# A one-core decoder layer: tables' tiles in pairs and comparisons in quarters, and scales spread along rows by transposes

### What is the reference?

```python
# quantised linear layer, twice for each of the 4 batch entries
x_q = clip(round(xs / x_scale), -127, 127)      # x_scale, w_scale: one number a row
w_q = clip(round(ws / w_scale), -127, 127)
out = x_q @ w_q.T * x_scale * w_scale.T         # w_scale.T: a scale for each column of out

# mixture of experts: E = 8 experts, A = 64 atoms, NS = 2048 positions, H = 256
deltas = softmax(expert_atom_weights) @ atoms            # (8, 64) @ (64, 2048)
weighted = deltas * sigmoid(importance)                  # (8, 2048)
rows, cols = mask_idx // H, mask_idx % H                 # 2048 positions, some twice
contrib = segment_sum((xt[:, cols] * vals).T, rows)      # vals: weighted, mixed by the routing
out = xt @ W.T + contrib.T
```

### What does the change do?

The importance and the atoms are loaded folded: columns 0 to 1023 in the first rows, columns 1024 to 2047 in as many rows below. One transpose then turns two tiles of importance at once, and one matmul with a block-diagonal mix (128 x 16) makes two tiles of deltas, so 8 transposes and 8 matmuls stand in place of 16 and 16; the tables' tiles then lie in pairs, and `turn_of` says where. VectorE makes a second copy of the mix and one copy more out of PSUM. `same`, `earlier` and `dup` are made in four parts of 512 columns instead of two of 1024, at places of their own, and the last step of the place computation gets a place of its own. The scatters begin three places earlier, as do the loads of the table; the wall's halves begin one place earlier, and the sums are read two places later. In the quantised step the diagonal and the ones are gone: a transpose reads one column of scales 128 times (a broadcast with stride 0), which gives the row in all partitions.

```diff
@@ -82,6 +82,11 @@
...
     return sum(who(x) == who(c) for x in range(c + 1))
+def turn_of(t):
+    return t % (NS_TILES // 2) * 2 + t // (NS_TILES // 2)
@@ -128,9 +133,10 @@
...
 WT_AT = [100, 108]
-SCATTER_AT = 57
-RAW_AT = 150
-WALL_AT = 161
+SAME_AT, EARLIER_AT, DUP_AT, PLACE_AT = (21, 22, 27, 28), (33, 39, 41, 46), (35, 40, 45, 51), (52, 53)
+SCATTER_AT = 54
+RAW_AT = 147
+WALL_AT = 160
@@ -151,7 +157,7 @@
...
-        ident, ones = sb("ident", [P, P]), sb("ones", [P, P])
+        ident = sb("ident", [P, P])
@@ -180,7 +186,7 @@
...
         dw_rows, dw_t = sb("dw_rows", [P, TB, INNER]), sb("dw_t", [P, D])
-        diag, row = sb("diag", [P, TB, P]), sb("row", [P, S])
+        row = sb("row", [P, S])
@@ -215,7 +221,8 @@
...
         atoms_imp = tenant(1, "atoms_imp", [P, NS])
-        atoms_sb, imp_sb = atoms_imp[0:ATOMS, :], atoms_imp[96:96 + EXPERTS, :]
+        atoms_sb, imp_sb = atoms_imp[:, 0:NS // 2], atoms_imp[0:2 * EXPERTS, NS // 2:]
@@ -226,8 +233,9 @@
...
         halves = tenant(1, "halves", [P, NS_TILES, 2 * EXPERTS], F32R)
-        mix = tenant(1, "mix", [P, ATOMS])[0:EXPERTS, :]
-        mix_t = tenant(1, "mix_t", [P, EXPERTS])[0:ATOMS, :]
+        mix_twice = tenant(1, "mix_twice", [P, 2 * ATOMS])[0:EXPERTS, :]
+        mix = mix_twice[:, 0:ATOMS]
+        mix_t = tenant(1, "mix_t", [P, 2 * EXPERTS])
@@ -351,7 +359,7 @@
...
             sem(n) for n in ("rows_turned", "inv_made", "rounded", "clipped", "q_turned", "q_t_made"))
-        diag_made, row_spread, row_made = sem("diag_made"), sem("row_spread"), sem("row_made")
+        row_spread, row_made = sem("row_spread"), sem("row_made")
@@ -361,7 +369,7 @@
...
         dve_step, pool_step = sem("dve_step"), sem("pool_step")
-        CONSTS = 8
+        CONSTS = 7
@@ -488,7 +496,9 @@
...
                                pattern=[[-1, P]], channel_multiplier=BLK).then_inc(blocks_made, 1)
-            pool.dma_start(imp_sb, a["L0_ffn_importance"]).then_inc(imp_in, 16)
+            for half in range(2):
+                pool.dma_start(imp_sb[half * EXPERTS:(half + 1) * EXPERTS, :],
+                               a["L0_ffn_importance"][:, half * NS // 2:(half + 1) * NS // 2]).then_inc(imp_in, 16)
@@ -499,7 +509,7 @@
...
                                pattern=[[-1, P]], channel_multiplier=1).then_inc(masks, 1)
-            pool.memset(ones[:, :], 1.0).then_inc(consts, 1)
+            pool.memset(mix_t[:, :], 0.0).then_inc(masks, 1)
@@ -535,7 +545,7 @@
...
                     out=table, out_offset=bass.IndirectOffsetOnAxis(ap=place[:, t:t + 1], axis=0),
-                    in_=summed[:, t * EXPERTS:(t + 1) * EXPERTS], in_offset=None,
+                    in_=summed[:, turn_of(t) * EXPERTS:(turn_of(t) + 1) * EXPERTS], in_offset=None,
@@ -660,7 +670,9 @@
...
                 if n == 1:
-                    pool.dma_start(atoms_sb, a["L0_ffn_atoms"]).then_inc(atoms_in, 16)
+                    for half in range(2):
+                        pool.dma_start(atoms_sb[half * ATOMS:(half + 1) * ATOMS, :],
+                                       a["L0_ffn_atoms"][:, half * NS // 2:(half + 1) * NS // 2]).then_inc(atoms_in, 16)
@@ -849,10 +861,13 @@
...
             def spread(g, second):
-                pe.wait_ge(diag_made, 2 * g + second + 1)
+                pe.wait_ge(inv_made, 3 * g + 2 * second + 1)
...
                 for j in range(TB):
-                    last = pe.matmul(bank_w(g)[:, j * P:(j + 1) * P], ones[:, :], diag[:, j, :], start=True, stop=True)
+                    at = 2 * second + j
+                    last = pe.transpose(bank_w(g)[:, j * P:(j + 1) * P], q_scale[:, at:at + 1].broadcast_to([P, P]),
+                                        ident[:, :])
@@ -947,32 +962,30 @@
...
                       .then_inc(idx_turned, 1)
-                    pe.wait_ge(imp_in, 16)
-                    pe.wait_ge(idx_turned, 1)
-                    for t in range(NS_TILES):
-                        last = pe.transpose(link_ps[:, P + t * EXPERTS:P + (t + 1) * EXPERTS],
-                                            imp_sb[:, t * P:(t + 1) * P], ident[96:96 + EXPERTS, 96:96 + EXPERTS])
+                    pe.wait_ge(imp_in, 32)
+                    for t in range(NS_TILES // 2):
+                        at = P + 2 * t * EXPERTS
+                        last = pe.transpose(link_ps[:, at:at + 2 * EXPERTS], imp_sb[:, t * P:(t + 1) * P],
+                                            ident[0:2 * EXPERTS, 0:2 * EXPERTS])
...
                     pe.wait_ge(gates_exp, 1)
-                    pe.transpose(link_ps[0:ATOMS, 0:EXPERTS], mix, ident[0:EXPERTS, 0:EXPERTS]).then_inc(mix_turned, 1)
-                for part8 in range(8):
-                    if s == ATOMS_MM + part8:
-                        if part8 == 0:
-                            pe.wait_ge(atoms_in, 16)
+                    pe.transpose(link_ps[:, 0:EXPERTS], mix_twice, ident[0:EXPERTS, 0:EXPERTS]).then_inc(mix_turned, 1)
+                for t in range(NS_TILES // 2):
+                    if s == ATOMS_MM + t:
+                        if t == 0:
+                            pe.wait_ge(atoms_in, 32)
                             pe.wait_ge(mix_read, 1)
-                        for t in range(2 * part8, 2 * part8 + 2):
-                            last = pe.matmul(link_ps[:, t * EXPERTS:(t + 1) * EXPERTS], atoms_sb[:, t * P:(t + 1) * P],
-                                             mix_t, start=True, stop=True)
-                        last.then_inc(deltas_made, 1)
-                    if s == SAME_MM + part8:
-                        if part8 == 0:
+                        pe.matmul(link_ps[:, 2 * t * EXPERTS:2 * (t + 1) * EXPERTS], atoms_sb[:, t * P:(t + 1) * P],
+                                  mix_t[:, :], start=True, stop=True).then_inc(deltas_made, 1)
+                    if s == SAME_MM + t:
+                        if t == 0:
                             pe.wait_ge(scaled_made, 1)
-                        for t in range(2 * part8, 2 * part8 + 2):
-                            last = pe.matmul(link_ps[:, 2 * t * EXPERTS:2 * (t + 1) * EXPERTS], same[:, t, :],
-                                             halves[:, t, :], start=True, stop=True)
+                        for tile in (2 * t, 2 * t + 1):
+                            at = turn_of(tile)
+                            last = pe.matmul(link_ps[:, 2 * at * EXPERTS:2 * (at + 1) * EXPERTS], same[:, tile, :],
+                                             halves[:, at, :], start=True, stop=True)
@@ -1441,13 +1454,6 @@
...
                 dve.reciprocal(q_inv[:, cols], q_scale[:, cols]).then_inc(inv_made, 1)
-                if which != 1:
-                    dve.wait_ge(inv_made, 3 * g + which + 1)
-                    at = which
-                    dve.tensor_tensor(diag[:, :, :], ident[:, :].unsqueeze(1).broadcast_to([P, TB, P]),
-                                      q_scale[:, at:at + TB].unsqueeze(2).broadcast_to([P, TB, P]), ALU.mult)\
-                       .then_inc(diag_made, 1)
@@ -1529,10 +1535,13 @@
...
                     then(dve.reciprocal(mix_s[:, 2:3], mix_s[:, 1:2]))
+                    then(dve.tensor_scalar(mix_twice[:, ATOMS:], mix, mix_s[:, 2:3], None, ALU.mult))
...
                     dve.wait_ge(mix_turned, 1)
-                    dve.tensor_copy(mix_t, link_ps[0:ATOMS, 0:EXPERTS]).then_inc(mix_read, 1)
+                    dve.wait_ge(masks, 4)
+                    dve.tensor_copy(mix_t[0:ATOMS, 0:EXPERTS], link_ps[0:ATOMS, 0:EXPERTS])
+                    dve.tensor_copy(mix_t[ATOMS:, EXPERTS:], link_ps[ATOMS:, 0:EXPERTS]).then_inc(mix_read, 1)
@@ -1540,13 +1549,18 @@
...
                     then(dve.reciprocal(gates[:, :], gates[:, :]))
-                for half, at in ((0, ATOMS_MM), (1, ATOMS_MM + 3)):
-                    if s == at:
-                        tiles = slice(half * 8, half * 8 + 8)
+                for part4 in range(4):
+                    tiles = slice(part4 * 4, part4 * 4 + 4)
+                    if s == SAME_AT[part4]:
...
                                                idx_row[:, :].rearrange("p (t s) -> p t s", t=NS_TILES)[:, tiles, :],
-                                               idx_f[:, tiles].unsqueeze(2).broadcast_to([P, 8, P]), ALU.is_equal))
+                                               idx_f[:, tiles].unsqueeze(2).broadcast_to([P, 4, P]), ALU.is_equal))
+                    if s == EARLIER_AT[part4]:
+                        then(dve.tensor_tensor(earlier[:, tiles, :], same[:, tiles, :].bitcast(F32),
+                                               before[:, :].unsqueeze(1).broadcast_to([P, 4, P]), ALU.mult))
+                    if s == DUP_AT[part4]:
+                        then(dve.tensor_reduce(dup[:, tiles], earlier[:, tiles, :], AX.X, ALU.max))
@@ -1554,26 +1568,18 @@
...
                                       ALU.subtract).then_inc(scaled_made, 1)
-                if s == SAME_MM + 9:
+                if s == SAME_MM + 11:
...
                        .then_inc(summed_made, 1)
```

(12 more changed lines are left out.)

### What did one profiled run look like?

One profiled execution on the slowest core, in us unless ns is written; L12 is line 12 of the kernel. 1 busy time (PEld: TensorE's weight loads), 2 busy tenths in 40 slices (PEclk: granted clock), 3 DMA queues, 4 the chain that ended last, 5 costly groups with the idle time before them and its releaser, 6 DMA issues.

```text
span 450.8 us, 9064 instructions
## 1 busy us (share of the span) xinstructions
PE 419.7 (93%) x3122; PEld 391.3 (87%) x3122; DVE 343.9 (76%) x796; ACT 293.2 (65%) x760; POOL 248.1 (55%) x325
## 2 busy tenths in 40 slices
PE   7999999799999999999999999999999987999584
PEld 4889898799999999998999899989899976787473
DVE  1689779777787875779979788799888864676766
ACT  2557355576777778987777777777869755453321
POOL 5456242688977975786436461255575331714333
PEclk9999999899999999999999999999999998999869
DMA  8778965464447239202325340026510000000011
GB/s 204 191 231 157 170 171 89 136 122 124 102 103 131 49 116 250 57 2 84 93 61 161 103 95 8 1 95 114 105 50 2 1 1 0 1 1 0 2 47 47
DMA packets 41282, 39.21 MB, mean 87 GB/s; under 512 B 7276, under 2 KB 39756, under 8 KB 40780
## 3 DMA queue, kind: packets, MB, share of 16 engines
q1 hardware_dynamic: 38232, 36.62, 34.1%
q0 software_dynamic: 2624, 1.72, 2.4%
q10 hardware_dynamic: 380, 0.30, 0.3%
HBM read 35.39 MB, written 3.22 MB: 86 GB/s over the span
## 4 chain that ended last, share of the span: by engine, by line
PE 61%; DVE 17%; ACT 9%; issue 6%; POOL 5%; DMA 1%; ACTq 0%; POOLq 0%; DVEq 0%
PE qk_ps L671 5%; PE qk_ps L673 4%; PE qk_ps L672 4%; PE ptp L735 4%; PE score L671 3%; PE score L672 3%; PE score L673 3%; PE o_ps L671 3%; PE out_ps L671 3%; PE o_ps L673 3%; PE o_ps L672 3%; DVE qk_lo L1365 3%; PE out_ps L673 3%; PE out_ps L672 3%; ACT prob L1117 2%
## 5 line engine op out<-in xcount | busy, mean ns | idle before, releaser
L526 POOL TENSOR_SCALAR prob<-prob,rinv 128x256 f32<-128x256 f32 x128 | 79.6, 642 | 113.2 <-DVE rinv L1359 113.2
L513 POOL TENSOR_TENSOR w_lo<-code,w_hi 128x512 fp32r<-128x512 f32 x54 | 78.2, 1450 | 26.8 <-ACT w_hi L1096 26.6
L671 PE MATMUL qk_ps<-xt_hi,w_hi 128*128 128x256 f32 x252 | 77.9, 309 | 3.9 <-DVE qk_lo L1365 3.4
L673 PE MATMUL qk_ps<-xt_hi,w_lo 128*128 128x256 f32 x252 | 72.0, 286 | 0.0
L672 PE MATMUL qk_ps<-xt_lo,w_hi 128*128 128x256 f32 x252 | 71.9, 285 | 0.0
L1135 ACT ACTIVATE o_hi<-o_ps,bias 128x256 fp32r<-128x256 f32 x64 | 30.5, 477 | 60.1 <-PE o_ps L673 59.9
L1365 DVE SCALAR_TENSOR_TENSOR qk_lo<-qk_ps,bias,qk_hi 128x256 fp32r<-128x256 f32 x126 | 55.0, 478 | 18.8 <-ACT qk_hi L1127 18.1
L1117 ACT ACTIVATE prob<-score,negmax 128x256 f32<-128x256 f32 x128 | 59.8, 477 | 11.3 <-DVE negmax L1377 11.2
L1127 ACT ACTIVATE qk_hi<-qk_ps,bias 128x256 fp32r<-128x256 f32 x126 | 53.1, 477 | 9.6 <-PE qk_ps L673 9.3
L671 PEld LDWEIGHTS qk_ps<-xt_hi,w_hi 128*128 128x128 f32 x252 | 48.6, 193 | 7.3 <-DVE qk_lo L1365 3.2
L1377 DVE TENSOR_REDUCE negmax<-score 128x2 f32<-128x512 f32 x64 | 43.7, 682 | 10.3 <-PE score L673 9.8
(11 more groups left out here) (313 smaller groups left out, 1289.7 us busy)
## 6 DMA issues: line engine op xcount, KB each, us to landing
code<-in_L_attn_wq_codes SPq DMA_DIRECT2D x14, 256.0 KB, 2.7
code<-in_L_attn_wv_codes SPq DMA_DIRECT2D x14, 256.0 KB, 3.0
code<-in_L_attn_wo_codes SPq DMA_DIRECT2D x14, 256.0 KB, 2.8
scal<-in_L_attn_wo_scales SPq DMA_DIRECT2D x56, 64.0 KB, 3.2
scal<-in_L_attn_wq_scales SPq DMA_DIRECT2D x52, 64.0 KB, 3.8
code<-in_L_attn_wk_codes SPq DMA_DIRECT2D x13, 256.0 KB, 2.6
scal<-in_L_attn_wk_scales SPq DMA_DIRECT2D x52, 64.0 KB, 3.8
scal<-in_L_attn_wv_scales SPq DMA_DIRECT2D x52, 64.0 KB, 4.0
```

Source lines behind the costliest of these rows:

```text
L513: pool.tensor_tensor(weights(c, w_lo_sb), code[c % STAGES][:, :], weights(c, w_hi_sb).bitcast(F32), ALU.subtract).then_inc(w_lo["pool"], 1)
L526: pool.tensor_scalar(prob[n % 2][:, q, :], prob[n % 2][:, q, :], rinv[n % 2][:, q:q + 1], 1.0, ALU.mult, ALU.mult).then_inc(prob_made, 1)
L671: pe.matmul(dst, lh, rh, start=start, stop=False)
L673: return pe.matmul(dst, ll, rh, start=False, stop=stop)
```

### What were the times without the change?

| | |
|---|---|
| median of 3 runs | 452.19 us (451.73 to 452.28) |
| the profiled execution | 452.58 us, its span 450.8 us |
| PE, DVE, ACT, POOL busy | 93%, 76%, 65%, 55% of the span |
| the chain that ended last | PE 61%, DVE 17%, ACT 9%, issue 6%, POOL 5%, DMA 1% |
| granted TensorE clock, mean | 0.979 |

### What did the forecast say?

TensorE's queue was taken to bound up to about 58 us, VectorE from about 68 to 82 us; 2.7 + 2.0 + 0.6 + 1.3 + 0.2 - 0.6 = 6.2 us gave 446.0 us, 8 times in 10 between 443.2 and 449.2 us.

### What happened to the run time?

Faster: a run takes 1.0% less time than it did.

| | before | after |
|---|---|---|
| median, same chip | 451.96 us (451.66 to 452.28, 4 runs) | 446.12 us (445.79 to 448.05, 4 runs) |
| ratio, 95% interval | | 0.9899 (0.9869 to 0.9928) |
| span of the profiled execution | 450.8 us | 444.0 us |
| PE, DVE, POOL busy | 419.7, 343.9, 248.1 us | 407.4, 340.7, 245.4 us |

The ratio is an estimate with its interval and not the quotient of the two medians, which is 0.9871 here.

A forecast was written before the change was run, and what follows sets the result against it.

The forecast's parts named there:

- The pairs: Up to about 58 us, TensorE's queue bounds; tiles in pairs halve importance transposes and atoms' products, 2.7 us together.
- the importance: Ahead of 58 us on TensorE: 16 transposes costing 1.12 us become half, 0.56 us gained.
- The atoms' bursts: Ahead of 58 us on TensorE: eight bursts of four passes at 0.54 us, half of each goes, 2.2 us.
- The comparisons in quarters: About 68 to 82 us, VectorE's chain: work spread over places 33 to 51 shrinks TensorE's hole and the low-clock loss.
- the 2.0 and 0.6 counted: 2.0 us of TensorE's missing 2.4 regained; 0.6 us, half the 1.2 lost to the 0.70 clock behind the hole.
- The spread by transposes: Eight spreads, each 0.23 us shorter, 1.9 us of which 1.3 counted; diagonal off VectorE, 0.2 us more.
- The 0.6 us against: Early in the kernel: two loads and one mix more, on DMA already well used, cost some 0.6 us.
- The way to the slower side: Strongest counter-case: delayed VectorE low halves and a slow repeated-column load, giving 453.5 us; slower by over 0.2% had chance 0.03.
- A delayed step: Quarters at places 33 and 35 and later sums delay VectorE's low halves; hole moves, second joins, 5 us more.
- A slow load of a repeated column: In the spread, the weight load of a column read 128 times is slow, costing 2.5 us.

### Why the predicted time held, and which of its steps did not

The main cause of the measured gain is TensorE's queue ahead of 58 us, shortened by the pairs: importance and atoms folded to twice the rows and half the tiles. Alone they bring the kernel to a ratio of 0.9907 of its time before (447.49 us against 451.00, 3.5 us), where the whole change has 0.9899 (446.12 against 451.96, 5.8 us). The predicted 446.0 us lies beside the measured 446.12, but that is luck: the sum came out by errors that cancel. (The three parts alone, pairs, quarters with their scatters and spread, -0.0093, +0.0011 and -0.0041 of the time, add to -0.0123, beside -0.0101 of the whole and within the intervals.)

- **The pairs were taken to be worth 2.7 us; this term was mis-sized.** TensorE's queue was the chain there, as predicted, and the importance gave its 0.8 us (0.56 had been counted). The atoms' bursts, however, were priced as half of 0.54 us, eight times, 2.2 us, and gave 4.0. A burst really cost 0.73 us before, counted from the distance of two bursts (1.45 us) less the six matmuls between them, and 0.21 us after. With the folded weights but as many passes as before, a burst costs 0.44 us and the kernel's ratio is 0.9939. So by the traces 1.6 us of the gain is the number of passes, and over 2 us comes from weights of 128 rows in place of 64. The Trainium skill, in "TensorE: Matmul & The Clock Gate", section "LDWEIGHTS", says that a weight load costs by its columns and not by its rows. The durations agree (182 to 189 ns with 64 rows, 188 to 192 with 128), so the load's own duration is not the difference.
- **The comparisons in quarters were taken to be worth 2.6 us with the clock; the mechanism was right, and the step that failed is that nothing was charged for the scatters' new place.** From step 7 to step 10 of the loop the trace after gains 3.9 us, more than the 2.0 and 0.6 counted: TensorE is busy 4.00 of 4 us from 74 to 78 and the granted clock stays at 1.00 from 82 to 86 us, where it was 0.70. From step 10 to step 22 it gives back 3.6 us. The scatters had moved from place 57 to 54, the first of a step, and each waits for the one before to land. There GpSimd stands in that wait (14.3 us in total, 2.7 before, and 2.1 us more for the first scatter's places to be computed) ahead of dividing the probabilities, and TensorE waits 3.7 us for these. With quarters and scatters' places but without the rest, the kernel took 451.40 us, a ratio of 1.0011. The whole change with the scatters one place later, behind the division, took 442.56 us, a ratio of 0.9827; TensorE did not wait for the probabilities at all, and none of the gain was given back by step 22.
- **The spread by transposes was taken to be worth 1.5 us with the diagonal; the size held roughly, one of its causes had not been counted.** Alone it gives a ratio of 0.9959 (0.9928 to 0.9991), 1.8 us. Passes fell from four to two, 0.47 to 0.23 us. The weight load of a column read 128 times takes 133 to 137 ns, as that of the importance's rows does in the kernel before (133 to 138). But of the 2.4 us that its trace gains from step 0 to the end, 1.1 lie behind TensorE's last idle stretch (near 425 us), where the granted clock is back at 1.00 two us sooner, which the prediction had not seen.
- **The 0.6 us against, for more loads on well used DMA engines and one mix more, was not seen.** Four experiments with the folded loads started step 0 at 23.8 to 24.4 us, the kernel before at 24.2. That the trace after started it at 22.6 us is not of the change: three early products took 3.2 us there and 6.0 us in a kernel that does the same work up to that point. It flatters the comparison of the two spans by 1.6 us.
- **The way to the slower side named two dangers.** A delayed step did come: TensorE waits 1.5 us for `halves` near 58 us, where it waits 0.5 us with the pairs alone and 0.7 with the quarters alone; 0.61 us of VectorE's chain ahead of it is the first quarter of `earlier`, and step 7 loses 1.1 us. A slow load of a repeated column did not.

What stays open: why a pass with 64 rows of weights costs more than one with 128, why the clock returns earlier in the last chain, and why one execution ran three early products at nearly twice the speed.

### What carries over to other kernels?

Price a small insert in a matmul stream by the distance between two inserts less the work between them, not by the length that its group has in the profile; and see whether folding can fill the 128 rows of the weights: here that was worth more (over 2 us) than halving the passes (1.6 us). When work is hung into an ordered loop, a place is not only early or late: an instruction that may wait for a transfer belongs behind the step's work for the bottleneck engine, and one place of six was worth about 3 us here. A gain that a change brings at one point and loses at another shows in a table of leads by step, and not in the total.

### What did the runs show of the hardware?

- A burst of four float32 passes between 128-row matmuls cost TensorE 0.73 us with weights of 64 rows (64 x 128) and 0.44 us with 128 rows; the first pass came 0.21 us behind its neighbour in the first case and 0.12 in the second. The weight loads took 182 to 189 and 188 to 192 ns.
- A transpose of one column read 128 times with stride 0 took 270 to 295 ns a pass, with weight loads of 133 to 137 ns; the float32 product by a diagonal had loads of 186 to 193 ns, two for each product.
- The same wait of 1.5 us in TensorE's queue near 58 us left the granted clock at 1.00 in two traces and took it to 0.64 over the 4 us from 60 us on in a third; the third lost 1.6 us in one step.
- A scatter of 128 rows landed in 3.0 to 7.2 us (median 4.5) in the kernel after, and in 2.9 to 5.1 us (median 3.6) when it was issued one place later.
- The start of the first step moved by 1.5 to 1.8 us between executions of kernels that do the same work up to there. A product of 4 rows and 512 columns near 6 us took 1.1 us in one of them and 2.0 to 2.1 us in the others.
